# Weights' transfers behind the second unit's bands, second normalisation, turns back and second layer reordered in a convolution block on eight cores

**Profiler page.** One profiled execution on the slowest core, in us unless ns is written; L12 is line 12 of the kernel. 1 busy time (PEld: TensorE's weight loads), 2 busy tenths in 40 slices (PEclk: granted clock), 3 DMA queues, 4 the chain that ended last, 5 costly groups with the idle time before them and its releaser, 6 DMA issues.

```text
span 205.9 us, 3970 instructions; the slowest of 8 cores (202.1 to 205.9 us)
## 1 busy us (share of the span) xinstructions
PE 156.0 (76%) x1585; PEld 117.9 (57%) x1585; DVE 143.6 (70%) x312; ACT 120.0 (58%) x203; POOL 57.6 (28%) x84
## 2 busy tenths in 40 slices
PE   0079596405999989999997999998699999994000
PEld 0067295305999989998995667653355545452000
DVE  5958993200466764598778989899599987714993
ACT  2009792300347787997597689888798777312300
POOL 8801890029960000000307696000000000000850
PEclk9999557855799999999999999999699999999555
DMA  6867325589199999980000000000000000000356
GB/s 187 220 126 136 97 78 122 156 149 183 36 211 200 187 214 224 211 182 6 3 2 2 3 0 0 3 2 0 0 0 3 0 0 3 2 0 0 111 160 189
DMA packets 16489, 17.54 MB, mean 85 GB/s; under 512 B 2361, under 2 KB 14777, under 8 KB 16470
## 3 DMA queue, kind: packets, MB, share of 16 engines
q1 hardware_dynamic: 15126, 17.24, 36.0%
q10 hardware_dynamic: 1344, 0.04, 0.5%
HBM read 14.58 MB, written 2.70 MB: 84 GB/s over the span
## 4 chain that ended last, share of the span: by engine, by line
PE 51%; DMA 15%; DVE 11%; SPq 10%; ACT 8%; issue 2%; DVEq 1%; POOL 0%; POOLq 0%
PE psum L1067 12%; PE psum L910 11%; PE psum L1033 11%; DMA area<-kz_d 10%; PE psum L1071 6%; SPq L261 5%; SPq L267 4%; PE psum L927 3%; ACT XT L487 3%; DMA kz_d<-KQ 3%; DVE xn_words L860 2%; DMA kraw<-cw 2%; DVE XT L857 2%; DVE am L750 2%; PE psum L947 2%
## 5 line engine op out<-in xcount | busy, mean ns | idle before, releaser
L910 PE MATMUL psum<-XT,area 128*128 128x96 f16 x672 | 42.6, 224 | 12.7 <-DMA area<-kz_d 11.4
L910 PEld LDWEIGHTS psum<-XT,area 128*128 128x128 f16 x672 | 41.2, 143 | 13.2 <-DMA area<-kz_d 11.6
L630 DVE TENSOR_TENSOR XT<-psum,XT 64x384 f16<-64x384 f32 x24 | 13.4, 558 | 32.0 <-ACT XT L408 31.7
L359 POOL TENSOR_TENSOR xn_words<-area,XT 64x512 f32<-64x512 f32 x3 | 7.4, 2495 | 64.2 <-ACT area L535 64.2
L408 ACT ACTIVATE XT<-psum 64x384 f16<-64x384 f32 x24 | 11.9, 498 | 22.4 <-PE psum L898 22.1
L478 ACT ACTIVATE area<-psum,b1s 128x768 f32<-128x768 f32 x24 | 21.6, 901 | 4.9 <-PE psum L1033 4.0
L750 DVE TENSOR_REDUCE am<-area 128x1 f32<-128x1536 f32 (+2 forms) x14 | 20.8, 1512 | 1.2 <-ACT area L478 1.2
L515 ACT ACTIVATE area<-area,gm 128x768 f32<-128x768 f32 x24 | 20.4, 927 | 1.4 <-DVE gm L797 1.4
L351 POOL TENSOR_SCALAR xn_words<-X,VR,SM 96x192 f32<-96x192 f32 x26 | 15.4, 694 | 10.3 <-DVE SM L728 10.3
L870 PE MATMUL psum<-identf,area 128*96 128x128 f32 x32 | 8.1, 395 | 11.6 <-DMA area<-x 11.6
L416 ACT ACTIVATE CO<-psum 128x384 f32<-128x384 f32 x24 | 11.7, 497 | 8.1 <-PE psum L910 7.8
(11 more groups left out here) (155 smaller groups left out, 335.4 us busy)
## 6 DMA issues: line engine op xcount, KB each, us to landing
area<-kz_d SPq DMA_DIRECT2D x48, 224.0 KB, 5.7
area<-x SPq DMA_DIRECT2D x3, 512.0 KB, 6.2
out<-XT SPq DMA_DIRECT2D x2, 512.0 KB, 2.9
area<-x SPq DMA_DIRECT2D x3, 256.0 KB, 9.7
out<-xn_words SPq DMA_DIRECT2D x3, 256.0 KB, 2.9
area<-w SPq DMA_DIRECT2D x5, 114.8 KB
area<-w SPq DMA_DIRECT2D x5, 114.0 KB
out<-XT SPq DMA_DIRECT2D x1, 384.0 KB, 2.5
```

The lines of the kernel that those rows point to most:

```text
L630: v.tensor_tensor(out=halves(k, pair, 1), in0=turned4(pair), in1=halves(k, pair, 0), op=ALU.subtract) \
L910: last = t.matmul(o, BAND[k % SLOTS][:, 2 * g + pair, :, a], XT[:, k * UG + g, pair, :, a:a + H], start=(a == 0), stop=(a == KS - 1))
```

**Timings so far.**

| what | value |
|---|---|
| time, median of 3 runs | 208.17 us (208.16 to 210.29) |
| profiled execution, time | 207.74 us |
| profiled execution, span of its slowest core | 205.9 us (cores 202.1 to 205.9) |
| TensorE matmul busy | 156.0 us, 76% of the span |
| VectorE / ScalarE / GpSimd busy | 143.6 / 120.0 / 57.6 us |
| band transfers (kz_d) | 48 of 224 KB, 5.7 us from issue to landing |
| weight transfers | 5 of 114.8 KB and 5 of 114.0 KB |
| mean granted TensorE clock of that core | 0.888 |

**Task.**

```python
x = x + _L0_conv_ref(_ln_c(x), L0_conv_weight)       # 7x7 depthwise, 192 channels, 32x32 pixels
t = _to_tokens(x)
def _L0_ffn_ref(x, W1, b1, W2, b2):
    h = _bitlinear(x, W1, b1)                        # 192 -> 768, signs of W1
    h = jax.nn.gelu(h, approximate=False)
    out = _bitlinear(h, W2, b2)                      # 768 -> 192, signs of W2
    return out
def _quantize_activations_groupwise(x):
    ...
    gamma = jnp.max(jnp.abs(ag))
    xq = xq.at[g * gs:(g + 1) * gs].set(jnp.clip(ag * QB / (gamma + EPS), -QB + EPS, QB - EPS))
t = t + _L0_ffn_ref(_ln_t(t), L0_ffn_W1, L0_ffn_b1, L0_ffn_W2, L0_ffn_b2)
```

**Change tried.** The store of the symmetric kernels is issued by ScalarE instead of SyncE. The weights come in four transfers instead of ten, behind the bands of unit 1 instead of unit 0. The folds on GpSimd also wait until VectorE has done its columns of the first normalisation; sums and signs of the weights move one unit later. TensorE gets dummy matmuls (keep_busy) from the start on and more of them up to the first unit, other counts later on. In the second normalisation the first two chunks are shared by VectorE (three columns) and ScalarE (one), and GpSimd begins with the third. Of the 12 pieces that are turned back, seven are done before the tokens, two after the first layer, and three after the first largest value is spread (ScalarE brings them in after the second chunk's GELU). In the second layer, chunks 1 to 7 do all matmuls of the lower 128 output channels first and then all of the upper 64, where they alternated.

```diff
@@ -54,6 +54,7 @@
 RP2 = C // GROUPS
 WTN = (3 * HID + MT * C) // 2
 PREP = 15
+WLOADS = 4
 
 PIECES = ((0, 14), (14, 24), (24, 32))
 NORM_ACT = ((0, 1, 2, 3, 4, 5), (14, 15, 16, 17, 18), (24, 25))
@@ -64,10 +65,12 @@
 SPLIT = 4
 HIR = 3
 FOLDS = 4
-SIGNS = {3: (0, 2), 4: (2, 4), 5: (4, 6), 6: (6, 8), 7: (8, 10)}
+SIGNS = {4: (0, 2), 5: (2, 4), 6: (4, 6), 7: (6, 8), 8: (8, 10)}
+SUMS = 4
 FINAL = (((0, H // 4), (H // 4, H)), ((0, H),), ((0, H),))
 
-BUSY_CONV, BUSY_TOKENS, BUSY_HIDDEN, BUSY_SECOND = 52, 12, 6, 11
+BUSY_START, BUSY_WAIT, BUSY_TURN = 44, 24, 3
+BUSY_CONV, BUSY_NORMAL, BUSY_COLUMNS, BUSY_TOKENS, BUSY_HIDDEN, BUSY_SECOND = 40, 44, 16, 22, 6, 4
 
 
 def build(nc, x, cw, w1, b1, w2, b2, gain, out):
@@ -169,7 +172,7 @@
         m1p = [psum[:, i * 512:(i + 2) * 512].rearrange("p (h n) -> p h n", h=2)[:, :, 0:NT] for i in (4, 6)]
         m2a = [bank[i][:, 0:NT] for i in (4, 5)]
         m2b = [bank[i][:, 0:HT] for i in (6, 7)]
-        home = [bank[i][:, 0:BACKW * BH] for i in (7, 0, 3, 4, 5, 7, 0, 3, 1, 2, 4, 5)]
+        home = [bank[i][:, 0:BACKW * BH] for i in (7, 0, 3, 4, 5, 7, 0, 4, 5, 0, 1, 2)]
         across = bank[3][:, 0:P]
         top = [gs[:, k:k + 1] for k in range(2)]
 
@@ -229,13 +232,14 @@
         def normal_on(u):
 
             w = columns(u)
-            return (w[0:2], w[2:3], w[3:4]) if u < 2 else ((), (), w)
+            return (w[0:3], w[3:4], ()) if u < 2 else ((), (), w)
 
 
         BACKS = W // BACKW + WH // BACKW
         BACK_FIRST = W // BACKW
         BACK_EARLY = 1
-        BACK_USED = (None,) * 5 + (0, 1, 2, None, None, 3, 4)
+        BACK_USED = (None,) * 5 + (0, 1) + (None,) * 5
+        BACK_ROWS, BACK_LATE = 7, 9
 
         TOKENS_AT = [(1, 3)] * (PAIRS - 1) + [()]
 
@@ -246,9 +250,8 @@
             for b in range(B):
                 sp.dma_start(NATU[:, b * H:(b + 1) * H, :], x[b, P:C].rearrange("c (h w) -> c h w", h=H)).then_inc(ld_x[1], 16)
 
-            sp.wait_ge(ker_step, 9)
-            sp.dma_start(kz_d.rearrange("(p s) n -> p (s n)", s=2), KQ[:, :, :, :, :].rearrange("p s t l a -> p (s t l a)")) \
-                .then_inc(st_ker, 16)
+            f1 = w1[0:GROUPS * 3 * RP1, :].rearrange("(g p r) c -> p g (r c)", g=GROUPS, r=3)
+            f2 = w2[0:GROUPS * RP2, :].rearrange("(g p) f -> p g f", g=GROUPS)
             sp.wait_ge(st_ker, 16)
             for k in range(NU):
                 if k < SLOTS:
@@ -259,12 +262,12 @@
                     c = i % PC
                     dst = BANDF[k % SLOTS][i * W:(i + 1) * W].bitcast(F16).rearrange("p (q c n) -> p q c n", q=2 * UG, c=PC)
                     sp.dma_start(dst[:, :, c, :], band_source(k, c)).then_inc(ld_band[k % SLOTS], 16)
-                if k == 0:
-                    for q in range(GROUPS):
-                        sp.dma_start(w1w[0:RP1, q, :], w1[q * 3 * RP1:(q + 1) * 3 * RP1, :]
-                                     .rearrange("(p r) c -> p (r c)", r=3)).then_inc(ld_w, 16)
-                    for q in range(GROUPS):
-                        sp.dma_start(w2w[0:RP2, q, :], w2[q * RP2:(q + 1) * RP2, :]).then_inc(ld_w, 16)
+                if k == 1:
+                    sp.wait_ge(ld_x[1], 16 * B)
+                    for rows_of in (slice(0, RP1 // 16 * 16), slice(RP1 // 16 * 16, RP1)):
+                        sp.dma_start(w1w[rows_of], f1[rows_of]).then_inc(ld_w, 16)
+                    for rows_of in (slice(0, RP2 // 16 * 16), slice(RP2 // 16 * 16, RP2)):
+                        sp.dma_start(w2w[rows_of], f2[rows_of]).then_inc(ld_w, 16)
             for b in range(B):
                 for i, (a, z) in enumerate(FINAL[b]):
                     sp.wait_ge(finL, sum(len(f) for f in FINAL[:b]) + i + 1)
@@ -319,7 +322,8 @@
             pool.memset(W2F[:, :, GROUPS * RP2:], 0.0).then_inc(prep_done, 1)
 
 
-            pool.wait_ge(ld_w, 32 * GROUPS)
+            pool.wait_ge(ld_w, 16 * WLOADS)
+            pool.wait_ge(xnV, W - sum(len(n) for n in (*NORM_ACT, *NORM_POOL)))
             n = 0
             for w, f, rp, width in ((w1w, fold1, RP1, 3 * C), (w2w, fold2, RP2, HID)):
                 src = w
@@ -345,7 +349,8 @@
             pool.tensor_tensor(out=ST[:, :, 2], in0=ST[:, :, 2], in1=ST[:, :, 3], op=ALU.add).then_inc(mixA, 1)
 
             pool.wait_ge(cols, NU)
-            for u in range(NCH):
+            pool.wait_ge(tnV, 2)
+            for u in range(2, NCH):
                 pool.wait_ge(nm2, taken(u))
                 for w in normal_on(u)[2]:
                     last = pool.tensor_scalar(XN[:, w, :], X[:, w, :], VR[:, w:w + 1], SM[:, w:w + 1], ALU.mult, ALU.add)
@@ -371,6 +376,9 @@
             for e in range(2):
                 act.dma_start(b2s[e * C1:(e + 1) * C1, 1:2], b2[P:C].rearrange("(p o) -> p o", o=1)).then_inc(ld_b, 16)
             act.dma_start(gains[:, :], gain).then_inc(ld_b, 16)
+            act.wait_ge(ker_step, 9)
+            act.dma_start(kz_d.rearrange("(p s) n -> p (s n)", s=2), KQ[:, :, :, :, :].rearrange("p s t l a -> p (s t l a)")) \
+                .then_inc(st_ker, 16)
 
             def bring(j):
                 act.wait_ge(tr1, j + 1)
@@ -486,11 +494,9 @@
                     o = X1U[:, (i - BACK_FIRST) * BACKW:(i - BACK_FIRST + 1) * BACKW, :]
                 act.activation(o, home[i].rearrange("p (w n) -> p w n", w=BACKW), ACT.Copy).then_inc(xev, 1)
 
-            for i in range(BACK_FIRST + 2):
+            for i in range(BACK_ROWS):
                 bring_back(i)
             deviation2(0)
-            for i in range(BACK_FIRST + 2, BACKS):
-                bring_back(i)
             act.wait_ge(cols, NU)
             normal2(0)
             normal2(1)
@@ -507,6 +513,8 @@
 
             act.wait_ge(warm, 1)
             act.activation(tab[:, 0:1], eps[:, 0:1], ACT.Gelu).then_inc(warm, 1)
+            for i in range(BACK_ROWS, BACK_LATE):
+                bring_back(i)
 
             def gelus(u):
                 act.wait_ge(gsc, 1)
@@ -525,6 +533,9 @@
             for u in range(NCH + 2):
                 if u < NCH:
                     gelus(u)
+                if u == 1:
+                    for i in range(BACK_LATE, BACKS):
+                        bring_back(i)
                 if u >= 2:
                     result(u - 2)
 
@@ -668,9 +679,9 @@
             dve.wait_ge(pads, 2)
             low1(0)
             for k in range(NU):
-                if k == 3:
+                if k == SUMS:
                     weight_sums()
-                if k == 4:
+                if k == SUMS + 1:
                     weight_means()
                 if k + 1 < NU:
                     low1(k + 1)
@@ -865,6 +876,11 @@
             t = nc.tensor
             pe.wait_ge(consts, 2)
 
+            def keep_busy(on, m, n, times, at=0):
+
+                for _ in range(times):
+                    t.matmul(bank[on][:, at:at + n], m[:, 0:P], m[:, 0:n], start=True, stop=True)
+
             def turn_first(j):
                 for i in range(2):
                     t.transpose(bank[j % 8][0:BH, i * C:i * C + P], NATL[:, :, 2 * j + i], identf[:, :])
@@ -874,14 +890,18 @@
                     last = t.transpose(bank[j % 8][0:BH, i * C + P:(i + 1) * C], NATU[:, :, 2 * j + i], identf[0:C1, 0:C1])
                 last.then_inc(tr1, 1)
 
+            pe.wait_ge(consts, 6)
+            keep_busy(7, ident, P, BUSY_START, 2 * C)
             pe.wait_ge(ld_x[0], 16 * B)
             for j in range(8):
                 turn_first(j)
+            keep_busy(7, ident, P, BUSY_WAIT, 2 * C)
             pe.wait_ge(ld_x[1], 16 * B)
             for j in range(8):
                 turn_last(j)
             for j in range(8, W // 2):
                 pe.wait_ge(ev_x, j - 7)
+                keep_busy(j % 8, ident, P, BUSY_TURN, 2 * C)
                 turn_first(j)
                 turn_last(j)
 
@@ -941,16 +961,14 @@
                         last = t.transpose(t2[m][:, q, :], w2s[q][0:RP2, 3 * step + m, :], ident[0:RP2, 0:RP2])
                 last.then_inc(prep_t, 1)
 
-            def keep_busy(on, m, n, times):
-
-                for _ in range(times):
-                    t.matmul(bank[on][:, 0:n], m[:, 0:P], m[:, 0:n], start=True, stop=True)
-
             pe.wait_ge(consts, 7)
             pe.wait_ge(ev_x, W // 2)
             pe.wait_ge(nm, STATS - 1)
             keep_busy(7, ident, P, BUSY_CONV)
+            pe.wait_ge(nm, STATS)
+            keep_busy(7, ident, P, BUSY_NORMAL)
             to_columns(0)
+            keep_busy(7, ident, P, BUSY_COLUMNS)
             for k in range(NU):
                 pe.wait_ge(ld_band[k % SLOTS], 16 * CG * (k // SLOTS + 1))
                 if k >= 2:
@@ -1001,19 +1019,16 @@
             pe.wait_ge(x1, P // UC)
             to_rows(NU - 1)
             pe.wait_ge(x1, NU - 1)
-            for i in range(BACK_EARLY, BACK_FIRST):
+            for i in range(BACK_EARLY, BACK_ROWS):
                 x_back(i)
-            pe.wait_ge(x1, NU)
-            for i in range(BACK_FIRST, BACKS):
-                x_back(i)
 
 
```

(30 more changed lines are left out.)

**Predicted.** Where the change acts first, the prediction took TensorE to be bound by a transfer; convolution -10.8, turns back -1.4 and second layer -2.5 sum to -14.7 us, so 193.5 us, range 188 to 199.5.

**After the run.** Change in run time: -7.2%.

The changed kernel takes 193.84 us (median of 4 runs, 193.44 to 194.49) against 208.65 us; the ratio is 0.928, with a 95% interval of 0.9219 to 0.9342. The profiled execution took 193.63 us, the span of its slowest core (core 6) is 191.7 us, the other cores 188.0 to 190.5 us. Ratios in this document, with their intervals, leave disturbed runs out; a median alone may contain some.

The account below looks back on a forecast made before the run.

Parts of the forecast that it names:

- with the weights behind unit 1's bands that wait should go: Convolution, unit 1: its 10.78 us wait for bands behind the weights in SyncE's queue goes once the weights come later.
- The clock, 2 us from the dummies: Convolution, units 0 and 1: dummy matmuls keep TensorE's clock up, worth up to 3.7 us, of which 2 counted.
- 2 us taken back by the transfers: Convolution: it then runs close to its transfers and unit 2's bands stand behind the weights, so 2 us are lost again.
- The convolution's 10.8 us: Convolution in total: 10.8 us gained, from unit 1's wait going and the clock, less 2 us taken back.
- The turns back, 1.4 us: Ahead of the second normalisation: three fewer of ten pieces brought back on ScalarE are 1.9 us, about 1.4 counted.
- The second layer, 2.5 us: Second layer: four switches fewer in each of seven chunks at 0.12 us each, about 3.4 us, of which 2.5 counted.
- The way to the other side: Unit 2 waits as long as unit 1 did, later folds hold VectorE and TensorE some 5 us; slower by over 1%: 0.04.

**Why the time came out as forecast, and why the main reason for it was wrong.**

The forecast was 193.5 us, and the kernel takes 193.84 against 208.65 before. The main cause of the gain is that the weights' transfers were cut at multiples of 16 rows: with the ten transfers replaced by four of 48 and 3, 32 and 6 rows at their old place, and nothing else changed, the time fell from 208.42 us by 12.0 us (ratio 0.9426); with the whole change but two transfers of 51 and 38 rows it was 208.08 us, no gain at all. The forecast gave the gain to the place of the transfers instead. That its number came out is luck: the same edit also cut the rows, which the forecast did not look at.

**The step that failed** is "with the weights behind unit 1's bands that wait should go". The forecast read rightly that unit 1 of the convolution waits 10.8 us for its bands behind the weights in SyncE's queue, and the wait did go, but not because the weights went behind these bands. With the four transfers put back behind unit 0's bands the changed kernel took 193.64 us, and the ten old ones moved behind unit 1's bands made the kernel before slower (ratio 1.0146), as unit 2 then waited 12.3 us. The order in this queue only chose who waits behind a slow transfer. The row that told the difference was there to be asked for: 23 to 28 us in the kernel before, a DMA share of 0.21 at 81 GB/s, with unit 1's bands still to come. The forecast had priced bands at 198 GB/s, but did not ask why 1.1 MB of weights took from 17 to 45 us. The splitting of rows stood in the diff and was passed over.

The Trainium skill, page "DMA: Bandwidth & Descriptors", section "Why a DMA increments its semaphore by 16 and not by 1", states that a transfer runs on the largest number of engines up to 16 that divides the slowest dimension of both its sides: an estimate by that is 3 engines for 51 rows, 2 for 38, and all 16 for 48 and for 32. The trace agrees in size: 0.21 of sixteen engines is the work of 3.4, and with the rows cut the same stretch shows 0.94 to 1.12. No row shows which engines they were.

**The clock, 2 us from the dummies: wrong.** The forecast counted 2 us because the new dummy matmuls should keep TensorE's clock up in units 0 and 1. With the dummies ahead of the convolution as before, the kernel took 192.0 us, no slower than with them, and the stretch from unit 0 to the turn of W1 34.25 us against 34.87 with them. In the profiled cores the first 28 matmuls do run in 1.82 us instead of 2.39, but four of the eight cores of the kernel before ran them in 1.82 us already. And 84 dummies end 1.8 us after the normalisation in the profiled core (0.6 to 0.8 us in the other seven). The price was too high as well: the 1.51 us that the forecast took for 28 matmuls at full clock was read where they follow others without a gap; after a pause they take 1.82 us at a granted clock of 1.00, so unit 0's first half had some 0.6 us to give and not 0.9.

What held the clock up for unit 1 was that the wait was gone. In the kernel before, TensorE ran nothing from 38.1 to 48.9 us, and the granted clock, 1.00 from 37 to 38 us, was down at 0.50, the lower of its two levels (1.2 GHz). This row shows busy time of PE, PEld, DVE, ACT and POOL, then granted clock, DMA share and GB/s:

```profile
...
43.00:48.00 5.00, 0.00 (x0) 0.00 (x0) 0.00 (x0) 0.00 (x0) 3.08 (x1) 0.50 0.73 158
...
```

Unit 1's first 28 matmuls then took 2.45 us. With the four transfers alone and no new dummies, 56 matmuls without a gap took 3.41 us, and the stretch from unit 0 to the turn of W1 fell from 47.11 to 34.22 us, as far as with the whole change (34.87).

**2 us taken back by the transfers: wrong place.** The forecast took 2 us back because unit 2's bands now stand behind the weights. After the change bands cost 0.3 us in the profiled core and at most 1.3 in any. But the convolution from the turn of W1 in unit 7 on got longer, from 19.95 to 21.47 us: ScalarE's signs of W2 now fall in the units in which it also copies the turned W1 (four of these signs, 3.5 us, between 70 and 92 us, where the same units had two before), and TensorE waits 1.1 us for it where it waited 0.4. Of the eight kernels measured, all five with the later sums and signs take 21.0 us or more there (medians over cores), all three with the earlier ones 19.95 or 19.96. The signs were not moved back by themselves, so this cause rests on that comparison and on the chain, and is not shown alone. The convolution's 10.8 us in the forecast are thus 12.2 less 1.5: a gain and a loss that were both put to the wrong causes and happen to give the same sum.

**The turns back, 1.4 us: right in size.** The forecast counted 1.4 us because ScalarE brings three fewer of ten pieces of x out of PSUM ahead of the second normalisation. From the first turn back to the first layer the time fell from 12.00 to 10.27 us; with the four transfers alone it stayed at 12.01. The first two token chunks were also shared out anew in this stage, and the two edits were not measured apart. The pieces moved behind the first layer cost nothing there: the way from the largest value to the second layer is 2.85 us before and 2.79 after.

**The second layer, 2.5 us: right.** The forecast counted four switches fewer in each of seven chunks between the lower 128 and the upper 64 output channels, at 0.12 us each. With its old order put back the kernel took 196.2 us, 2.4 us more, and the stage itself 2.85 us more. A chunk went from 4.74 to 4.28 us, which is 0.115 us for each of the four switches saved. The page "TensorEngine Tiling (Array Packing)" of the Trainium skill, section "Key Properties", says that changing the tiling mode drains TensorE. Here it is the change between 128 output rows and two halves of 64; its price agrees with that, while no row shows the drain itself.

**The way to the other side**, to about 211 us, was a wait at unit 2 as long as unit 1's and sums held by late folds. It is just what the kernel before showed with its ten transfers moved behind unit 1's bands: about 211.3 us, 12.3 us of waiting for bands and 4.5 us of VectorE waiting for the folds. It did not happen in the change because the transfers were no longer slow.

**What to carry to other kernels.**

When a transfer queue is late, look at the share of busy DMA engines in that very stretch before moving anything. A queue late at a share near 1 has its engines full; late at 0.2 it was here a matter of how a transfer in front was cut, and cutting rows at a multiple of 16 and sending the rest on its own gave 12.0 us. Where a change does several things to one transfer, price each by itself, and check whether dummy matmuls end before the work that they wait for.

**What the runs showed of the hardware that was not expected.**

Two transfers of 51 and 38 rows are as slow as ten: 0.22 of the engines and 68 GB/s from 28 to 33 us, and 15.4 us of waiting behind them; 48 + 3 and 32 + 6 rows of the same bytes ran, together with the bands, at a share of 0.94 to 1.14 and 150 to 220 GB/s between 23 and 38 us. And with only the transfers cut in the kernel before, unit 1 ran at full clock without a single new dummy, once unit 0's matmuls were followed by more work and not by a wait: 2.39 us for the first 28, then 56 in 3.41 us, so about 1.7 us for 28.
